# A mixture-of-experts stage in blocks of 128 slots in place of 256

### What does this kernel compute?

```python
def _expert(x, w_up, w_down):                      # 256 -> 1024 -> 256
    h = gelu(einsum('bsh,hf->bsf', x, w_up), approximate=False)
    return einsum('bsf,fh->bsh', h, w_down)

def _L0_ffn_ref(x, shared_up, shared_down, routed_up, routed_down, router_w):
    shared_out = _expert(x, shared_up[0], shared_down[0])
    probs = softmax(einsum('bsh,he->bse', x, router_w), axis=-1)
    top_k_prob, top_k_idx = top_k(probs, 2)
    onehot = one_hot(top_k_idx, 8)
    gates = einsum('bsk,bske->bse', top_k_prob, onehot)
    routed_out = 0
    for e in range(8):
        routed_out = routed_out + gates[..., e:e+1] * _expert(x, routed_up[e], routed_down[e])
    return shared_out + routed_out + x
# x = x + _L0_ffn_ref(_layernorm(x), ...)
```

### What does the change do?

The block size RB goes from 256 to 128. The length of the list follows: 23 blocks of 256 (5,888 slots) become 39 of 128 (4,992 slots). The tail has six blocks of one tile in place of three of two tiles, and the shared expert's part ahead of the loop keeps its ten tiles. The PSUM tile for transposed rows keeps its old layout, with each half in its own 2 KB, the pair of buffers for h uses half of the old tile, SyncE issues one more load in a loop of its own, and VectorE combines two tiles after each tail block from the third on, in place of four after each.

```diff
-RB = 2 * P
+RB = P
 ROUTED = (T * TOPK + E * (RB - 1)) // RB
-TAIL = 3
+TAIL = 6
 SHARED = NT - TAIL * RB // P
 SLOTS = (ROUTED + TAIL) * RB
@@ routed_experts_phase
-    BESIDE = 4
-    assert ROUTED % 2 == 1 and TAIL >= 2
+    BESIDE = 2
+    assert ROUTED % 2 == 1 and TAIL >= 2 and (TAIL - 1) * BESIDE <= SHARED
...
-        assert NT * 2 * D == 2 * 2 * NF * RB
-        hT = m.xhl[:].rearrange("p t r d -> p (t r d)").rearrange("p (b r n) -> p b r n", b=2, r=2)
+        assert NT * 2 * D >= 2 * 2 * NF * RB
+        hT = (m.xhl[:].rearrange("p t r d -> p (t r d)")[:, 0:2 * 2 * NF * RB]
+              .rearrange("p (b r n) -> p b r n", b=2, r=2))
...
-        p_x = m.pb("p_x", [P, 2, 2 * KC * RB], BF16, st)
+        p_x = m.pb("p_x", [P, 2, 2 * CH], BF16, st)[:, :, 0:2 * KC * RB]
@@ sync
                     store(b - 1, (b - 1) % 2)
+                for b in range(ROUTED + 5, NB):
+                    sp.wait_ge(s_xt, b - 1)
+                    load(b, b % 2)
                 for t in range(NT):
@@ vector
                     else:
                         add_y(b - 1)
-                        for tiles in range(tiles, tiles + BESIDE):
-                            combine(tiles)
-                        tiles += 1
+                        if b > ROUTED + 1:
+                            for t in range(tiles, tiles + BESIDE):
+                                combine(t)
+                            tiles += BESIDE
                 add_y(NB - 1)
```

### What did one profiled run look like?

One profiled execution on the slowest core, in us unless ns is written; L12 is line 12 of the kernel. 1 busy time (PEld: TensorE's weight loads), 2 busy tenths in 40 slices (PEclk: granted clock), 3 DMA queues, 4 the chain that ended last, 5 costly groups with the idle time before them and its releaser, 6 DMA issues. The chain is left out here.

```text
span 1318.4 us, 23174 instructions
## 1 busy us (share of the span) xinstructions
PE 1114.7 (85%) x8522; PEld 702.8 (53%) x8542; DVE 912.0 (69%) x1570; ACT 504.5 (38%) x664; POOL 314.5 (24%) x192
## 2 busy tenths in 40 slices
PE   4882444299999589999999999988899999999992
PEld 2451333267676223333333333325898888888882
DVE  5669999866647689888888888813765444444454
ACT  2340222146453205566666666674312111111120
POOL 3119999800004001000000000001463000000036
PEclk9896776599999859999999999999799999999997
DMA  5075766500001737006006000001394111111124
GB/s 186 1 247 196 249 222 224 191 0 0 0 0 48 153 79 88 2 2 88 1 2 78 11 2 2 1 2 64 147 417 141 48 48 48 48 48 48 48 66 144
DMA packets 59518, 111.73 MB, mean 85 GB/s; under 512 B 6013, under 2 KB 47934, under 8 KB 55998
## 3 DMA queue, kind: packets, MB, share of 16 engines
q1 hardware_dynamic: 56382, 102.46, 26.7%
q0 software_dynamic: 3072, 8.39, 2.0%
HBM read 66.40 MB, written 44.43 MB: 84 GB/s over the span
## 5 line engine op out<-in xcount | busy, mean ns | idle before, releaser
L875 DVE TENSOR_REDUCE mx_part<-p_ring 128x1 f32<-128x512 f32 (+4 forms) x640 | 333.5, 576 | 49.5 <-PE p_ring L791 31.9
L846 ACT ACTIVATE pw<-p_st 128x1024 f32<-128x1024 f32 (+4 forms) x296 | 258.1, 919 | 165.5 <-PE p_st L762 164.6
L791 PE MATMUL p_ring<-ks,qs 96*128 96x512 bf16 (+4 forms) x640 | 200.8, 355 | 21.0 <-DMA qs<-q_parts 12.4
L762 PE MATMUL p_st<-qs,ks 98*128 98x512 bf16 (+4 forms) x592 | 158.4, 355 | 1.8 <-ACT pw L846 1.1
L791 PEld LDWEIGHTS p_ring<-ks,qs 96*128 96x128 bf16 x640 | 58.8, 98 | 189.1 <-DVE mx_part L875 138.7
L779 PE MATMUL p_acc<-pw,vg 128*32 128x512 f32 (+4 forms) x1184 | 142.3, 553 | 2.5 <-POOL pw L861 2.0
L1440 ACT ACTIVATE h<-p_h 128x1024 f32<-128x1024 f32 x52 | 53.2, 1023 | 230.9 <-PE p_h L1054 230.9
L861 POOL TENSOR_SCALAR_AFFINE_SELECT pw<-pw 128x512 f32<-128x512 f32 (+1 forms) x52 | 33.0, 634 | 402.3 <-ACT pw L846 402.3
L1054 PE MATMUL p_h<-xT,w_sb 128*128 128x256 bf16 x1104 | 124.7, 273 | 1.3 <-DVE xT L1452 0.4
L1067 PE MATMUL p_y<-w_sb,xhl 128*128 x1104 | 124.3, 273 | 0.0
L1054 PEld LDWEIGHTS p_h<-xT,w_sb 128*128 x1104 | 107.1, 98 | 16.7 <-issue 4.2
(11 more groups left out here) (159 smaller groups left out, 1418.9 us busy)
## 6 DMA issues: line engine op xcount, KB each, us to landing
w_img<-whl SPq DMA_DIRECT2D x18, 1024.0 KB, 4.9
w_sb<-w_img SPq DMA_DIRECT2D x8, 2048.0 KB, 22.3
w<-in_L_ffn_routed_up SPq DMA_DIRECT2D x8, 1024.0 KB, 6.9
w<-in_L_ffn_routed_down SPq DMA_DIRECT2D x8, 1024.0 KB, 7.5
xb<-x_slots SPq DMA_DIRECT2D x26, 256.0 KB, 2.7
x_slots<-zeros SPq DMA_DIRECT2D x23, 256.0 KB, 3.3
y_slots<-ysb SPq DMA_DIRECT2D x23, 256.0 KB, 2.2
ks<-k_parts SPq DMA_DIRECT2D x24, 208.0 KB, 7.6
```

The costliest lines, as they stand in the source:

```text
L762: last = pe.matmul(p_st[0:keys[j], pair, h, off:CH], ks[:, g % 2, hh * KT + j * P:hh * KT + j * P + keys[j]], qs[:, g % 2, hh * T + c * CH ...
L791: last = pe.matmul(bank[:, 0:w], qs[0:STACK, g % 2, h * T + i * P:h * T + (i + 1) * P], ks[0:STACK, g % 2, h * KT + k0:h * KT + k0 + w], s ...
L846: a.activation(pw[0:keys[j], n % PRING, 2 * pair:2 * pair + 2, off:CH], p_st[0:keys[j], pair, :, off:CH], ACT.Exp, scale=1.0 / 4.0).then_i ...
L875: v.reduce_max(mx_part[:, h * TPC + i % TPC, k0 // CH:k0 // CH + 1], bank[:, 0:w], AX_X).then_inc(s_taken, 1)
```

### What were the times without the change?

| what | value |
|---|---|
| time, median of three runs | 1321.49 us |
| runs | 1320.1, 1325.03, 1321.49 us |
| span of the profiled execution | 1318.4 us |
| PE busy in the span | 1114.7 us (85%) |
| DVE busy in the span | 912.0 us (69%) |
| ACT, POOL busy | 504.5 us (38%), 314.5 us (24%) |
| mean granted TensorE clock | 0.928 of full speed |
| up products of the expert part (L1054) | 1104, 124.7 us busy |
| down products of the expert part (L1067) | 1104, 124.3 us busy |
| gathers (L1365) | 32, 32.2 us busy, 1006 ns each |

### Faster or slower?

Slower: a run takes 4.0% more time than it did.

The kernel after takes 1376.73 us (median of four runs, 1375.04 to 1379.32), the kernel before 1322.41 us beside it (four runs, 1320.1 to 1325.03): a ratio of 1.0405, 95% interval 1.0382 to 1.0427. It is 54 us slower, where 32 us faster was forecast.

The account below looks back on a forecast made before the run. TensorE was taken to bound the routed loop: 2.80 + 0.27 + 2.62 = 5.69 us, with the number's reading 5.75 to 5.8 a block; 39 blocks about 225 us against 254.3, plus 3 us in the tail, gave 1,289.5 us, range 1,284 to 1,300.

Parts of the forecast that it names:

- the term for the up group of a block: Routed loop: 48 up products of 128 columns take 2.80 us a block, as in the shared expert ahead of the loop.
- the claim that TensorE's products set the time: Routed loop: TensorE has little idle time, two blocks of 256 take 22.11 us, and halving the columns nearly halves the time.
- strongest way to slower: Routed loop: register-addressed products can't follow each other in under 96 ns; block 7.5 us, about 1,360 us; slower got 0.05.
- the reading of the expert's number: Routed loop: reading it adds about 0.1 us to a block's 5.69 us, giving 5.75 to 5.8.
- the transposes: Routed loop: a block's 4 transposes take half of 0.54 us, that is 0.27 us.
- the end: After the last routed copy: gathers begin 3.1 us later, VectorE's last sum ends 44 us after that; the saving arrives whole.
- Fewer padded slots: Routed blocks: 4,992 slots computed in place of 5,888, tokens or padding costing alike; 32 us less with the earlier tail.
- The down group: Routed loop: a block's 24 down products of 256 columns take half of 5.24 us, that is 2.62 us.

### Why was the prediction wrong?

**The main cause.** The routed loop went from 11.06 us for a block of 256 to 8.05 us for a block of 128. TensorE's array could do the small block in 5.52 us; its sequencer, which hands it the instructions, could not feed it. The routed weights have an address that is known only at run time, so in a block 48 register operations on the sequencer (32 for the up products, 16 for the down products) add an offset to the expert's base. Before, they stood between 96 products of 256 columns; now they stand between 48 of 128 columns and 24 of 256, and the number of blocks rises from 23 to 39. With the addresses written as literals and the expert's number not read (every block then uses one expert's weights), and the same products and transfers, the kernel with blocks of 128 took 1277.9 us in place of 1376.7; the same edit in the kernel with blocks of 256 gave 1321.4 against 1322.4. The address work, the reading of the number included, thus costs 99 us at 128 and about 1 us at 256. The changed kernel's own trace agrees: where the granted clock fell to 0.69 for one up group, that group took 4.86 us, the next one 3.82, and the two blocks 16.12 us against 16.09. The array's speed did not set the pace.

**The step that failed** is the term for the up group of a block, 2.80 us, taken from the shared expert ahead of the loop, and with it the claim that TensorE's products set the time. Those products have the same shapes and weight loads, but fixed addresses. With register addresses the group took 4.22 us: 1.42 us more, over 39 blocks 55 us. The row was a good measure of the array and no measure of the sequencer. The prediction named this difference as its strongest way to slower, with a product every 96 ns and 1,360 us, and gave slower 0.05; the loop ran at 4.22 / 48 = 88 ns. The chance was too low, for the trace of the kernel before held no row of a register-addressed product under 109 ns, so nothing in it spoke against the rival.

**The second term that was mis-sized** is the reading of the expert's number, put at 0.1 us a block. The gaps ahead of the up groups measured 0.28 and 1.44 us, 0.86 us a block, 0.76 more than the term and about 30 us over 39 blocks. They depend on the first: with the arithmetic taken out and the loads kept, the kernel took 1283.9 us, and the loads' cost fell to 0.15 us for two blocks. In that kernel two readings run from 1157.0 us on while a down group streams from 1155.99 to 1158.61; in the changed kernel two run from 1167.7 to 1169.1 us and TensorE is idle from 1168.00 to 1169.44. The two misses, 55 + 30 = 85 us, make up nearly all of the 87 us from the 1,289.5 forecast to the 1376.7 measured. The rest is small: the transposes took 0.33 us a block in place of 0.27, and the end was 2 us shorter than before.

**The rival that products of 128 columns are slow in themselves** is excluded: in the tail of the changed kernel the same group with fixed addresses took 2.68 us in the chain, and the loop's own groups took the same 2.68 us with literal addresses. That the source of the address is slow is excluded too: with addresses straight from a register, no offset added and no number read in the loop, the kernel took 1279.1 us (one run), where with the offsets added it took 1339.1.

**What held.** Fewer padded slots do save time where the array sets the pace: with literal addresses in both, blocks of 128 took 1277.9 us and blocks of 256 took 1321.4, 43.5 us less, more than the 32 forecast, mainly since a block took 5.52 us and not 5.75, which is 9 us over 39 blocks. The down group (2.62 us) and the end also came as forecast: 45.6 us from the last routed copy to the last sum, 47.6 before.

**How the sequencer's time adds up** is only bounded. An operation lasts 46 ns in the trace, and if that were its whole cost, half of the up group's operations would still have left the group at about 3.2 us. With that half taken out, and the expert's number not read in the loop, the kernel took 1282.9 us (one run, 1339.1 with all of them) and the group 2.68 us, the array's own pace. A block fell from 6.94 to 5.52 us by 16 operations, so if they are alike one holds the sequencer for at least 1.42 / 16 = 0.089 us, an estimate from these two kernels. The Trainium skill, Perfetto Trace Analysis, Sequencer Loop, says that engine instructions are pushed into a queue while control instructions are run by the sequencer itself. The trace agrees: the 46 ns register operations stand on the sequencer's own track. What fills the rest of the 89 ns no row shows, and it stays open.

### What carries over to other kernels?

Before products are made shorter, compare them with the work of the sequencer between them, and not only with the same products elsewhere: a group with fixed addresses says nothing about one whose addresses are computed. In the view of one source line, see how far the last sequencer operation stands ahead of the last product: here 1.9 us at 256 columns, 0.1 us at 128. A lead that shrinks to nothing costs twice, once for the operations (61 us here) and again for the loads that it used to cover (38 us). Every kernel here that got the time back leaves out the routing's choice of weights for part or all of the work; how to keep the choice and lose the operations, no run shows.

### What did the runs show of the hardware?

The cost of the address operations has a threshold: 32 for 48 products of 128 columns made a block 6.94 us, 16 left it at the array's 5.52 us, each time with 16 more for the 24 down products and without reading the expert's number.

Products of 128 columns, each with a weight load of its own, followed each other every 2.68 / 48 = 56 ns at the full granted clock, where half of a 256-column product's 109 ns is 55 ns, so the loads hid behind them almost entirely. The Trainium skill, TensorE: Matmul & The Clock Gate, Back-to-back issue gap, gives about 81 ns for such pairs of load and product, and about 56 ns only for a product without its load; the measurement here, with the loads, is 56 ns and decides.

The granted clock dipped in the changed loop, 0.69 in the stretch from 1169.4 to 1174.4 us, right after a gap of 1.44 us, and two more times; the kernel before, without such gaps, held 1.00 from 1014 to 1268 us. The same gap stands ahead of every second up group of the loop, mostly without a dip. The dips cost nothing that shows: pairs of blocks with one took 16.09 to 16.12 us, those without 16.09 to 16.15.
